# One-hots of weighted keys in the layer 1 sums, made by VectorE with two scalars per partition

## The edit

The one-hot of the keys no longer goes through `koh` and a table of numbers. VectorE makes each cell of `kw` by one `tensor_scalar` that compares the row of numbers 1 to 98 with the cell's key and multiplies by the cell's weight, both taken as f32 scalars per partition; that is 8 instructions for a group. Once a batch, VectorE copies the batch's 64 keys and 64 weights into a small f32 tile with fixed addresses. `loh` is made first in a group.

```diff
-                koh = sb("g_koh", [P, 2, 2, KEYS, CQ], BF16, ctx)
+                cur = sb("g_cur", [P, 2, 2, HALF], F32, ctx)
+                keys = numbers[:, 1:KEYS + 1]
...
-                        def one_hots(c, b):
+                        def fetch(n, bb):
+
+                            cells = bass.ds(n * HALF, HALF)
+                            v.tensor_copy(cur[:, bb, 0, :], key_tab[:, cells])
+                            v.tensor_copy(cur[:, bb, 1, :], w_tab[:, cells]).then_inc(cur_ready, 1)
+
+                        def one_hots(n, cc, bb):
+                            c, b = CB * n + cc, cc % NOH0
                             v.wait_ge(built, 2 * c + 2)
-                            cells = bass.ds(c * CP, CP)
-                            v.tensor_tensor(koh[:, b % 2, :, :, :],
-                                            key_tab[:, cells].rearrange("p (u r) -> p u r", u=2).unsqueeze(2).to_broadcast([P, 2, KEYS, CQ]),
-                                            number[:, :, :].unsqueeze(1).to_broadcast([P, 2, KEYS, CQ]), ALU.is_equal).then_inc(koh_made, 1)
-                            v.tensor_tensor(loh[:, b % NOH0, :, :], lo_tab[:, cells].unsqueeze(2).to_broadcast([P, CP, P]),
+                            v.tensor_tensor(loh[:, b, :, :], lo_tab[:, bass.ds(c * CP, CP)].unsqueeze(2).to_broadcast([P, CP, P]),
                                             iota.unsqueeze(1).to_broadcast([P, CP, P]), ALU.is_equal)
-                            v.wait_ge(koh_made, c + 1)
-                            v.tensor_tensor(kw[:, b % NOH0, :, :].rearrange("p (u r) k -> p u r k", u=2),
-                                            koh[:, b % 2, :, :, :].rearrange("p u k r -> p u r k"),
-                                            w_tab[:, cells].rearrange("p (u r) -> p u r", u=2).unsqueeze(3).to_broadcast([P, 2, CQ, KEYS]),
-                                            ALU.mult).then_inc(oh_ready, 1)
+                            if cc == 0:
+                                v.wait_ge(cur_ready, n + 1)
+                            for u in range(CP):
+                                at = cc * CP + u
+                                last = v.tensor_scalar(kw[:, b, u, :], keys, cur[:, bb, 0, at:at + 1], cur[:, bb, 1, at:at + 1], ALU.is_equal, ALU.mult)
+                            last.then_inc(oh_ready, 1)
...
                                 if known(n):
-                                    one_hots(CB * n + cc, cc)
+                                    if cc == 0:
+                                        fetch(n, bb)
+                                    one_hots(n, cc, bb)
```

More of the change, by code:

```diff
@@ L552, in stage_gru_sums @@
                 AT = sb("g_AT", [P, 2, TG * P], F32, ctx)
-                koh = sb("g_koh", [P, 2, 2, KEYS, CQ], BF16, ctx)
                 kw = sb("g_kw", [P, NOH0, CP, KEYS], F32, ctx)
                 loh = sb("g_loh", [P, NOH0, CP, P], F32, ctx)
-                number = sb("g_number", [P, KEYS, CQ], BF16, ctx)
+                cur = sb("g_cur", [P, 2, 2, HALF], F32, ctx)
                 hrow = sb("g_hrow", [P, 2, D + 1], F32, ctx)
@@ L567, in stage_gru_sums @@
                 ps_run = [ps(f"g_ps_run{k}", ctx) for k in range(2)]
-                consts, koh_made, oh_ready, built, evacd = (sem(f"g_{k}") for k in ("consts", "koh_made", "oh_ready", "built", "evacd"))
+                consts, cur_ready, oh_ready, built, evacd = (sem(f"g_{k}") for k in ("consts", "cur_ready", "oh_ready", "built", "evacd"))
                 turned, at_ready, rev_made, rev_added, applied = (sem(f"g_{k}") for k in ("turned", "at_ready", "rev_made", "rev_added", "applied"))
@@ L603, in _ @@
                     def _(g):
-                        g.iota(number[:, :, :], [[1, KEYS], [0, CQ]], 1, 0, allow_small_or_imprecise_dtypes=True).then_inc(consts, 1)
                         g.memset(hrow[:, :, D:D + 1], 1.0).then_inc(consts, 1)
@@ L632, in _ @@
                         v.wait_ge(added, 1)
-                        v.wait_ge(consts, 4)
+                        v.wait_ge(consts, 3)
                         def add_rev(n, s):
@@ L694, in _ @@
                     def _(s):
-                        s.wait_ge(consts, 4)
+                        s.wait_ge(consts, 3)
                         def make_run_oh(i, n, bb, e):
```

## What the kernel has to compute

```python
def _weighted_mean_agg(ft, w, src, dst, n_nodes):
    m = ft[src] * w[:, None]
    msum = jax.ops.segment_sum(m, dst, num_segments=n_nodes)
    wsum = jax.ops.segment_sum(w, dst, num_segments=n_nodes)
    safe = jnp.where(wsum > 0, wsum, 1.0)
    return jnp.where((wsum > 0)[:, None], msum / safe[:, None], 0.0)
neigh1 = _weighted_mean_agg(feat, w, src, dst, n)
neigh2 = _weighted_mean_agg(feat, w, dst, src, n)
```

## Where the time went without the edit

| what | value |
|---|---|
| median of 3 runs | 9528.63 us (9528.48 to 9531.08) |
| the profiled execution's own time / its span | 9527.29 us / 9525.6 us |
| 1500 to 2500 us: TensorE matmul busy | 968.33 us |
| 1500 to 2500 us: VectorE busy | 779.82 us |
| 1500 to 2500 us: ScalarE busy | 811.61 us |
| 1500 to 2500 us: GpSimd busy | 793.86 us |
| 1500 to 2500 us: granted TensorE clock | 1.00 |
| one small VectorE copy (128x49 f32, L988) | 200 ns |

### Profiler output for the unedited kernel

How to read it: one execution, slowest core, us unless ns; L and a number is a source line. 1 busy time by engine, 2 the same in 40 slices (tenths; PEclk the granted TensorE clock), 3 DMA queues, 4 the chain that set the end, 5 groups by cost and what they waited for, 6 DMA issues and landing times. The chain is left out here.

```text
span 9525.6 us, 239953 instructions
## 1 busy us (share of the span) xinstructions
PE 8678.2 (91%) x58595; PEld 6954.3 (73%) x58596; DVE 5875.2 (62%) x12350; ACT 5803.2 (61%) x15455; POOL 5456.4 (57%) x5229
## 2 busy tenths in 40 slices
PE   5999999999998899998997889989885899999998
PEld 4999999999997677775655666666654666666666
DVE  7777777777776677762125555555554555555555
ACT  5888888888885544441006777777763555555555
POOL 5777777777774000000004777777771677777775
PEclk7999999999999999999999999999998999999999
DMA  4111111111112122224534444444441222222222
GB/s 127 45 44 44 44 44 44 44 44 44 44 44 53 56 110 113 115 108 170 193 140 150 118 118 118 118 118 118 118 113 34 77 73 73 73 72 73 73 72 68
DMA packets 463688, 820.66 MB, mean 86 GB/s; under 512 B 160584, under 2 KB 330637, under 8 KB 443662
## 3 DMA queue, kind: packets, MB, share of 16 engines
q0 software_dynamic: 193536, 455.41, 17.8%
q1 hardware_dynamic: 269838, 362.05, 11.0%
HBM read 668.95 MB, written 147.99 MB: 86 GB/s over the span
## 5 line engine op out<-in xcount | busy, mean ns | idle before, releaser
L1777 POOL DMA_INDIRECT x<-table,p_gidx x1632 | 1543.2, 946 | 2373.9 <-ACT p_gidx L1814 1909.3
L615 POOL DMA_INDIRECT g_G<-table,g_runs x1776 | 2180.5, 1228 | 568.2 <-issue 530.6
L2230 POOL DMA_INDIRECT c_G<-table,c_gidx x1632 | 1556.6, 954 | 505.1 <-issue 492.7
L758 PE MATMUL g_ps_cell<-g_kw,g_loh 128*128 128x98 f32 x9472 | 1223.5, 273 | 27.7 <-DVE g_kw L674 27.7
L758 PEld LDWEIGHTS g_ps_cell<-g_kw,g_loh 128*128 128x128 f32 x9472 | 1153.6, 192 | 28.1 <-DVE g_kw L674 28.1
L769 PE MATMUL g_ps_rev<-g_hrow,g_AT 128*128 128x129 f32 x7252 | 1054.7, 282 | 95.6 <-ACT g_AT L735 66.1
L1868 PE MATMUL p_ps_sum<-x 128*96 128x256 f32 x3264 | 890.7, 396 | 166.5 <-DVE hid L1803 149.0
L769 PEld LDWEIGHTS g_ps_rev<-g_hrow,g_AT 128*128 128x128 f32 x7252 | 903.8, 192 | 131.2 <-ACT g_AT L735 94.0
L1803 DVE TENSOR_TENSOR hid<-hid,p_ps_sum 96x256 f32 x1632 | 678.4, 416 | 363.9 <-DVE hid L1803 359.8
L1868 PEld LDWEIGHTS p_ps_sum<-x 128*96 128x96 f32 x3264 | 477.3, 163 | 549.8 <-DVE hid L1803 204.5
L1858 PE MATMUL p_ps_pre<-own,p_lhs 128*128 x3264 | 811.9, 392 | 43.4 <-DVE x L1794 36.6
(11 more groups left out here) (346 smaller groups left out, 16638.3 us busy)
## 6 DMA issues: line engine op xcount, KB each, us to landing
adj_save<-a_A SPq DMA_DIRECT2D x74, 1568.0 KB, 5.1
a_A<-adj_save SPq DMA_DIRECT2D x74, 1568.0 KB, 6.6
c_ed<-in_edge_dram SPq DMA_DIRECT2D x1632, 25.0 KB
g_G<-table,g_runs POOLq DMA_INDIRECT x1776
x<-table,p_gidx POOLq DMA_INDIRECT x1632
p_lhs<-in_edge_dram SPq DMA_DIRECT2D x1632, 16.0 KB
c_G<-table,c_gidx POOLq DMA_INDIRECT x1632
table<-m_rows SPq DMA_DIRECT2D x17, 384.0 KB
```

Source lines behind the costliest of these rows:

```text
L615: g.indirect_dma_start(G[:, e % GR, q, 0:D], None, table, bass.IndirectOffsetOnAxis(ap=runs[:, n % 2, 0, RQ * e + q:RQ * e + q + 1], axis= ...
L758: last = pe.matmul(ps_cell[q % 2][:, r * KEYS:(r + 1) * KEYS], loh[:, b, cell, :], kw[:, b, cell, :], start=True, stop=True)
L1777: g.indirect_dma_start(G[:, H * b + q, :], None, table2, bass.IndirectOffsetOnAxis(ap=gidx[:, b, q:q + 1], axis=0)).then_inc(gathered[b], 16)
L2230: g.indirect_dma_start(G[:, H * b + q, :], None, table, bass.IndirectOffsetOnAxis(ap=gidx[:, b, q:q + 1], axis=0)).then_inc(gathered[b], 16)
```

## Measured

Change in run time: +1.6%.

| kernel | time, median | ratio to before, 95% interval |
|---|---|---|
| before | 9528.29 us (9522.18 to 9531.08, 8 runs) | |
| after the change | 9681.51 us (9677.66 to 9688.19, 8 runs) | 1.0162 (1.0151 to 1.0173) |

The change costs 153 us. Nearly all of it lies in the stage that it touches: the last reverse add of the stage starts at 3,174.7 us of the span, where it was 3,024.3 us (the first starts at 177.0 and 179.2 us). The profiled execution after has a span of 9676.9 us.

The account below looks back on a forecast made before the run. TensorE was taken to set the pace in layer 1's sums. VectorE's added work would mostly fit its idle time, with late adds costing TensorE about 30 us: from 9,528.29 before to 9,558 us, range 9,522 to 9,640.

Parts of the forecast that it names:

- about 0.55 us of work a group: VectorE, layer 1 sums: eight new instructions (2.05 us) and two copies replace 1.54 us, adding some 330 us in the stage.
- most of the new work vanishes: VectorE, 700 to 2500 us: near 200 us of new work goes mostly into 220 us of waits that can give way.
- about 1 us more a turn: TensorE, held back by VectorE's late reverse adds after the loop-turn gap: some 35 us over 37 turns, about 30 after evening out.
- The sum of VectorE's waits: VectorE, 700 to 2500 us: waits for free one-hot buffers, 143.8 us, and reverse products, 76.5 us, can give way, together 220.
- The gap of "2.7 us": VectorE, once a loop turn: among issue gaps of 84.8 and 57.8 us that cannot give way; late reverse adds expected after it.
- strongest way to a faster kernel: VectorE: eight instructions at about 0.15 us each shorten its work, TensorE's 29.2 us of waits go, ending at about 9,500 us.

## Afterwards

### Why the prediction missed

The forecast was 9,558 us, slower than before by 30; it was 9,681.5. The direction was right and the size was not, by a factor of five.

The main cause of the outcome is one that the forecast did not have. Instructions are loaded in blocks, and the longer program moved a break between two blocks to just behind the first instruction of VectorE's loop. At each of the 34 branches back to the loop's head, the engine's sequencer (which reads the program and hands the work on) then stops twice. At the turn read it took 3.0 us from the branch to the head and 2.6 us more from there to the body, where the kernel before stopped once, for 3.2 us. The engine's idle gap at the turn grew from 2.5 to 3.8 us. Moving the loop with eight idle one-element memsets ahead of it, and nothing else, took the changed kernel from 9,681.5 to 9,593.9 us, 88 of the 153, and the gap at the turns read from 3.95 to 1.55 us. The kernel before shows the same: with 64 idle memsets ahead, the break lay eight instructions into the turn; 7 more put it behind the first instruction and took that kernel from 9,516.2 to 9,584.4 us. So 2 to 2.5 us are lost a turn, most of the second stop or all of it, even where VectorE has its old work.

Point by point:

- That VectorE gets longer work, "about 0.55 us of work a group" for the new one-hots of weighted keys, was right. The eight instructions took 2.13 us a group, forecast at 2.05 from the same form in layer 4, in place of 1.54; VectorE's busy time rose by 311 us, forecast 330.
- That "most of the new work vanishes" into VectorE's idle time was right in kind. With the loop shifted, the rest of the change costs 66 us for 311 us of busy time.
- TensorE, held back by late reverse adds, was to lose "about 1 us more a turn", about 30 us in all: this is the term that was mis-sized. With the second stop out, the loss is the 66 us just named, 1.9 us a turn. Cutting the new instructions from 98 to 8 elements, which leaves out nearly all terms of the sums, takes off 0.49 us a group and gives back 63 us, with or without the second stop; with both cut instructions and shifted loop the kernel took 9,530.8 us, the time before. The sum of VectorE's waits, 220 us in 1,800, was set against the sum of the new work, near 200. A sum cannot say whether an idle time comes ahead of a late add or behind it: after the change VectorE still waited 111.8 us for free buffers while TensorE waited 80.7 us for VectorE. (The forecast counted 37 turns; the loop branches back 34 times.)
- The gap of "2.7 us" that "comes once a loop turn" was counted among the gaps that "cannot" give way: this is the step that failed. The gap was taken as a fixed price and only its after-effect was priced. It is the visible end of a stop of the sequencer, whose length depends on where the loop's head lies in a block. The change adds 58 instruction records a turn (340 to 398) and 194 ahead of the loop, and nothing in the forecast asked where the head would land. From the source lines of the loop one can see how long the stop is, and how much of it the engine's queued work hides. Where the new head lands could have been bounded only as a risk: an estimate from the 2.5 us gap of the kernel before is up to one more such gap in each turn, near 90 us. That would have made 9,558 into some 9,650 in the bad case, and the upper end of the range 9,730, which holds the measured time.

The Trainium skill, "Runtime: NRT & Kernel Launch", section "Instruction fetch mechanics", says that the sequencer fetches ahead only in sequence and that a taken branch to a page it does not hold stops it until that page has come. The trace agrees: 2.8 to 3.3 us from branch to head at every one of the branches back, with a load that starts 1.0 to 1.5 us behind nearly every branch. The same section gives blocks of 16 KiB, 256 instructions; here the measurement decides: the extra loads were 8 KB each, and within a turn of 398 records and 81.8 us they came some 25 us apart, about every 120 records.

The forecast's strongest way to a faster kernel was that each new instruction takes only 0.15 us. It did not come: they took 0.27 us each, and 0.20 us with only 8 elements. The Trainium skill, "Perfetto Trace Analysis", section "Optimizing Scalar/DVE Operations", says that an operation of VectorE carries a fixed cost of its own and that fewer, larger ones do better where the engine is saturated. The trace agrees: 90 elements fewer in each of eight instructions saved 0.49 of 2.13 us.

What stays open: the second stop cost 88 us with the long and with the short instructions, and the longer work 63 us with and without the second stop. Why the two losses add so evenly was not looked into, and the spread of the kernel with short instructions alone, 9,607 to 9,638 us, leaves room for unevenness. The kernel before with 64 memsets ahead gains 10 us, and nearly all of it lies in the shorter way from branch to head, 2.86 in place of 3.10 us in the mean; what shortens that way was not tested.

### What to carry to other kernels

Where a busy engine runs a loop with a body of some hundred instructions, a change of its program moves the loop against the blocks in which instructions are loaded, and that alone was worth 68 us in one version of this kernel and 88 in the other. Before judging such a change, compare the time from the branch to the loop's first instruction and from there to the body, in both traces, and time one version shifted by a few idle instructions; else the code's place is taken for the change's merit. And set new work against idle time by place, not by sum. VectorE, busy 780 us in 1,000 before, was busy 818 with the instructions cut to 8 elements and the loop shifted, at no cost; with 98 elements and the same shift it was busy 869, and TensorE's busy time fell from 969 to 954.

### What the runs showed of the hardware

- At a turn of VectorE's loop of 340 to 398 instruction records the body waits for instructions each time: 2.8 to 3.3 us from the branch to the loop's head, and 2.3 to 2.7 us more where a break between blocks follows directly. In the kernel before with 64 memsets ahead of the loop the break came behind eight instructions, and 1.7 us of one-hots handed to the engine hid all but 0.2 us of the second stop in the mean.
- A one-hot times a weight of 8 elements by `tensor_scalar` with two scalars per partition took 0.20 us in a row of eight, one of 98 elements 0.27 us: by the two figures, some three quarters of its time does not depend on its length.
- GpSimd's gathers were shorter where `koh` and the product had left VectorE: 1,229 ns each before, 1,103 ns after, with the same transfers; which of the two instructions had held them back was not tested. It brought nothing that shows: GpSimd waited for ScalarE's weighing instead, 301.2 us between 700 and 2500 us, where it had waited 23.2 us.
